# LayerNorm statistics moved from ScalarE to VectorE, in a new software-pipelined order, in a gated cross-attention block

## The chip, the cores and the metric

The kernel runs on one core of one Trainium2 chip. The metric is the device time of one execution in microseconds (us). The kernel before was timed three times: the median is 2017.43 us (2016.87 to 2022.02). The profile is of one further execution of it.

The engines are PE (TensorE, matrix products and transposes), DVE (VectorE), ACT (ScalarE), POOL (GpSimd) and SP (SyncE, which here only issues transfers). Each runs its own list of instructions in order and waits for the others by semaphores.

## The reference: what is computed

128 sequences of 128 tokens and 256 features go through a cross-attention with 16 heads of 16 features, and then through a gated feed-forward layer of width 704 whose inputs and weights are rounded to FP4 in blocks of 16 values. Both sublayers read a normalised input, and both are scaled by the tanh of a gate and added to their input:

```
def _layernorm(x, axis=-1, eps=1e-05):
    m = mean(x); v = var(x)
    return (x - m) / sqrt(v + eps)

x = x + tanh(g_xattn) * attention(_layernorm(x), ctx, ctx, W_q, b_q, ..., W_o, b_o)
x = x + tanh(g_ffn)   * ffn(_layernorm(x), w_gate, w_up, w_down)

ffn:  gate = fp4(x) @ fp4(w_gate).T ; y = fp4(x) @ fp4(w_up).T
      h = silu(gate) * y ;  out = fp4(h) @ fp4(w_down).T
fp4(x), per 16 values:  scale = max(|x|) / 6 ; nearest of 0, .5, 1, 1.5, 2, 3, 4, 6 times sign and scale
```

The mean and the variance are taken over the 256 features of a token, once on x and once on x1, the output of the attention sublayer.

## The kernel before, in words

**Tiling.** Two sequences make a group, so there are 64 groups of 256 tokens. Tokens lie on the 128 partitions, one sequence beside the other, so a group of x is a tile of 128x2x256 values. All weights stay in SBUF. Every float32 product is made of three products of fp32r parts: a high part that ACT copies out of PSUM (`high`, `hidden_high`) and a low part that DVE makes as PSUM minus the high part (`low_part`, `hidden_low`).

**Pipeline.** The work of a group is cut into steps, and each engine has one list of steps, written out by hand, that it runs once in each iteration of `for it in range(ITERS)`. `group(it, n)` says that a step in iteration `it` works on group `it - n`. So the lists are a software pipeline: in one iteration PE transposes the normalised input of one group, makes scores of another, and the down product of a third. `DEPTH`, here 8, is the number of iterations beyond the 64 groups in which the pipeline fills and drains. There is no scheduler: what stands in a list runs in that order, and an engine that waits for one step holds up all that stands behind it.

**What connects the engines.** Every result in PSUM that isn't a score or a value goes through a ring of four banks. `RING` lists the 20 uses of a group's iteration in the order in which PE writes them. `wait_bank` makes PE wait, ahead of use n, until the reader of use n-4 is done. The score bank is read by `row_max` on DVE (L783), and PE waits for it with `max_ready` before it writes the next scores.

**The two norms.** ACT makes the sums: `sums` (L564) passes each of the two sequences of a group through `Identity` with an accumulator, and `squares` (L570) passes them through `Square` with minus the mean as bias. Each of the two is followed by a read of the accumulator. POOL makes minus the mean (`minus_mean`, L429) between them and then, in `scale_of_squares`, the variance plus epsilon (L434), its power of -0.5 (L437) and the shift (L439). ACT applies scale and shift (`normalise`, L556). This happens for x (semaphores `ln1`, `ln1_scale`) and for x1 (`ln2`, `ln2_scale`), which DVE's `residual` (L800) has made just before.

**The FP4 rounding.** DVE does it in ten steps, `quantise` with `which` 0 to 9, on the normalised x1 (`quantise_x`, tiles qx) and on the hidden layer (`quantise_h`, tiles qh and h): block maximum (L713), scale (on POOL, `block_scale`, L475), reciprocal (L717), product (L719), a bit operation (L722), two on the exponent (L724, L726), an addition and a subtraction (L728, L730), and the product with the scale (L732). The steps stand between other work in DVE's list.

**POOL** further splits q and k into bfloat16 parts (`split_1` L443, `split_2` L447), splits the row maxima (`split_max`), multiplies gate and up (`product_A` L467, `product_C` L471) and adds the output bias (`add_bias` L480).

Of the kernel before, what the change touches and what calls it, by code (L numbers as in the profile page):

```python
# [5 lines left out]
P = 128  # L6
ALU = mybir.AluOpType
ACT = mybir.ActivationFunctionType
# [10 lines left out]
DEPTH = 8  # L19
# [18 lines left out]
def flamingo_block(nc, x, ctx_tokens, g_xattn, g_ffn, w_q, b_q, w_k, b_k, w_v, b_v, w_o, b_o, w_gate, w_up, w_down, out):  # L38
# [14 lines left out]
    with ExitStack() as ctx:  # L53
# [16 lines left out]
        minus_half = sb("minus_half", [P, 2])  # L70
        bq_t = sb("bq_t", [P, KD])
# [16 lines left out]
        sum1 = sb("sum1", [P, BATCHES])  # L88
        squares1 = sb("squares1", [P, BATCHES])
# [4 lines left out]
        sum2 = sb("sum2", [P, BATCHES])  # L94
        squares2 = sb("squares2", [P, BATCHES])
# [121 lines left out]
        def group(it, behind):  # L217
# [5 lines left out]
        RING = [(1, xnT_lo, 1, 1),  # L223
                (6, gu_read, 4, 3),
                (6, gu_act, 8, 6),
                (1, cT_lo, 1, 1),
                (6, gu_read, 4, 4),
                (1, qf_ready, 4, 4),
                (8, o_ready, 1, 1),
                (7, hqT_lo, 4, 1),  # L230
                (7, hqT_lo, 4, 2),
                (4, attn_ready, 2, 1),
                (1, kf_ready, 4, 4),
                (4, attn_ready, 2, 2),
                (5, xqT_lo, 1, 1),
                (1, v_ready, 1, 1),
                (7, hqT_lo, 4, 4),
# [3 lines left out]
                (4, x1_ready, 1, 1),  # L241
                (5, gu_read, 4, 2)]
        XNT, GU3, GU4, CT, GU5, QP, DN, HT0, HT1, OT0, KP, OT1, XQT, VP, HT2, AT, GU0, GU1, OP, GU2 = range(20)
# [60 lines left out]
        def _(sp):  # L304
# [79 lines left out]
            for it in range(ITERS):  # L384
                if (g := group(it, 0)) is not None:
                    load_x(g)
                if (g := group(it, 2)) is not None:
                    send_k(g, 0)
                if (g := group(it, 0)) is not None:
                    load_c(g)  # L390
                if (g := group(it, 2)) is not None:
                    send_k(g, 1)
                if (g := group(it, 2)) is not None:
                    send_q(g, 1)
                if (g := group(it, 2)) is not None:
                    send_q(g, 2)
                if (g := group(it, 2)) is not None:
                    send_k(g, 2)
                if (g := group(it, 2)) is not None:
                    load_ops(g)  # L400
                if (g := group(it, 1)) is not None:
                    send_q(g, 0)
                if (g := group(it, 8)) is not None:
                    store(g)
                if (g := group(it, 4)) is not None:
                    load_residual(g)
# [759 lines left out]
```

## Time and profile before

| | kernel before |
|---|---|
| median of three runs | 2017.43 us (2016.87 to 2022.02) |
| profiled execution | 2021.09 us |
| its span, first to last instruction | 2019.3 us |
| mean granted TensorE clock | 0.973 of full speed |
| PE busy | 1888.7 us, 94% |
| DVE busy | 1787.1 us, 89% |
| ACT busy | 1470.7 us, 73% |
| POOL busy | 1179.9 us, 58% |

Busy time is the time in which an engine had at least one instruction in work. The shares are over the whole span, with a set-up at its start, in which the weights are rounded and transposed; the first iteration's sums on ACT start at 57.0 us. What counts for the pipeline are the shares in the middle of the span.

### The profile page before, as it was taken

What the parts mean: (1) busy time and instruction counts of PE and PEld (TensorE: products, weight loads), DVE (VectorE), ACT (ScalarE), POOL (GpSimd) and SP (SyncE); (2) the same over time, 40 slices, a digit from 0 to 9 for tenths busy, and PEclk for the clock granted to TensorE, in tenths of its full rate; (3) what the DMA queues carried; (4) which work ended last, traced back from release to release, by engine and by line L of the source; (5) the groups of instructions that cost most, each with busy time, mean ns of one, the idle gap of its engine ahead of it and who ended that gap; (6) DMA issues with size and microseconds to landing.
All of it is one profiled execution on the core that took longest, in us unless ns stands there. A gap on an engine that the chain in (4) does not pass through costs nothing.

```text
span 2019.3 us, 50508 instructions
## 1 busy us (share of the span) xinstructions
PE 1888.7 (94%) x18232; PEld 1632.6 (81%) x18232; DVE 1787.1 (89%) x2606; ACT 1470.7 (73%) x3861; POOL 1179.9 (58%) x1740
## 2 busy tenths in 40 slices
PE   1568999999999999999999999999999999999996
PEld 1457888888888888888888888888888888888876
DVE  6236999999999999999999999999999999999997
ACT  1567877777877777777778777777777787777652
POOL 2235665666566666656666666666566656666551
PEclk6788999999999999999999999999999999999998
DMA  2465555455545555554555455545555554555300
GB/s 87 102 126 117 116 121 121 119 116 118 126 112 121 119 123 115 119 125 116 117 119 126 109 124 119 126 112 118 125 118 115 119 126 112 123 117 115 80 23 22
DMA packets 206471, 226.33 MB, mean 112 GB/s; under 512 B 27280, under 2 KB 193680, under 8 KB 193936
## 3 DMA queue, kind: packets, MB, share of 16 engines
q1 hardware_dynamic: 199696, 221.53, 48.2%
q8 instruction: 147, 2.41, 0.6%
q10 hardware_dynamic: 6528, 1.57, 0.4%
q14 instruction: 100, 0.82, 0.2%
HBM read 154.34 MB, written 67.11 MB: 110 GB/s over the span
## 4 chain that ended last, share of the span: by engine, by line
PE 71%; DVE 22%; DMA 2%; ACT 2%; issue 2%; SPq 1%; POOL 0%; ACTq 0%; DVEq 0%; POOLq 0%
PE ring L892 49%; PE ring L914 6%; PE s_bank L989 4%; PE st_bank L959 4%; DVE hqT L736 4%; PE pv_bank L977 4%; DVE qx_c L726 3%; DVE x L806 2%; DVE xn L732 2%; DVE xn L719 2%; PE ring L1009 2%; PE ring L932 1%; DVE qx_v L722 1%; DMA qs<-mT 1%; DVE qx_v L728 1%
## 5 line engine op out<-in xcount | busy, mean ns | idle before, releaser
L892 PE MATMUL ring<-wguT,xqT 128*128 128x512 f32 (+1 forms) x2304 | 581.2, 388 | 0.7 <-DVE xqT L736 0.7
L892 PEld LDWEIGHTS ring<-wguT,xqT 128*128 128x128 f32 x2304 | 401.3, 190 | 48.3 <-DVE xqT L736 1.9
L616 ACT ACTIVATE pr<-st_bank 128x512 f32<-128x512 f32 x512 | 307.1, 600 | 149.0 <-PE st_bank L959 147.2
L783 DVE TENSOR_REDUCE mneg<-s_bank 128x8 f32<-128x1024 f32 x256 | 310.1, 1211 | 53.0 <-PE s_bank L989 53.0
L429 POOL TENSOR_SCALAR neg<-sum 128x2 f32<-128x2 f32 x128 | 114.8, 897 | 255.1 <-ACT xn L564 250.5
L892 PE MATMUL ring<-wdT,hqT 128*128 128x256 f32 x1920 | 252.2, 284 | 0.0
L892 PEld LDWEIGHTS ring<-wdT,hqT 128*128 128x128 f32 x1920 | 240.2, 190 | 0.0
L959 PE MATMUL st_bank<-qs,ks 99*128 99x128 bf16 x2048 | 204.1, 222 | 17.5 <-DMA qs<-mT 12.2
L467 POOL TENSOR_TENSOR h<-u,yh 128x512 f32<-128x512 f32 x128 | 170.8, 1335 | 46.0 <-issue 41.9
L959 PEld LDWEIGHTS st_bank<-qs,ks 99*128 99x128 bf16 x2048 | 124.9, 99 | 78.0 <-issue 52.9
L989 PE MATMUL s_bank<-ks,qs 96*128 96x128 bf16 x2048 | 159.4, 221 | 10.3 <-DMA ks<-k_scr 8.5
L977 PE MATMUL pv_bank<-pr,va 128*32 128x128 f32 x4096 | 166.3, 280 | 0.5 <-ACT mT L581 0.5
L719 DVE SCALAR_TENSOR_TENSOR h<-h,qh_r 128x1408 f32<-128x1408 f32 x66 | 164.7, 2496 | 0.1
L599 ACT ACTIVATE u<-ring 128x192 f32<-128x192 f32 x128 | 42.4, 331 | 160.9 <-PE ring L892 107.6
L989 PEld LDWEIGHTS s_bank<-ks,qs 96*128 96x128 bf16 x2048 | 129.9, 99 | 30.1 <-issue 17.6
L736 DVE TENSOR_TENSOR hqT<-ring,hqT 128x512 fp32r<-128x512 f32 (+2 forms) x256 | 134.6, 547 | 22.0 <-ACT hqT L610 20.9
L977 PEld LDWEIGHTS pv_bank<-pr,va 128*32 128x32 f32 x4096 | 96.9, 109 | 46.6 <-issue 24.2
L437 POOL TENSOR_TENSOR rstd<-var_e,minus_half 128x2 f32<-128x2 f32 x128 | 116.5, 910 | 19.5 <-POOL var_e L434 0.9
L608 ACT ACTIVATE hqT<-ring 128x512 fp32r<-128x512 f32 (+2 forms) x256 | 110.5, 487 | 21.5 <-PE ring L1009 20.2
L447 POOL TENSOR_TENSOR qparts<-qf,qparts 128x512 bf16<-128x512 f32 x64 | 74.5, 1163 | 88.0 <-ACT qparts L550 88.0
L443 POOL TENSOR_TENSOR kf<-kf,kparts 128x512 f32<-128x512 f32 x64 | 74.4, 1162 | 84.6 <-ACT kf L545 84.6
L713 DVE TENSOR_REDUCE qh_amax<-h 128x88 f32<-128x1408 f32 x66 | 106.2, 1610 | 16.5 <-DMA gf<-in_g_ffn_dram 16.5
(135 smaller groups left out, 4759.3 us busy)
## 6 DMA issues: line engine op xcount, KB each, us to landing
ks<-k_scr SPq DMA_DIRECT2D x384, 128.0 KB, 6.8
q_scr<-qparts SPq DMA_DIRECT2D x384, 64.0 KB
k_scr<-kparts SPq DMA_DIRECT2D x384, 64.0 KB
qs<-q_scr SPq DMA_DIRECT2D x64, 384.0 KB, 4.7
x_in<-in_x_dram SPq DMA_DIRECT2D x64, 256.0 KB, 3.0
c_in<-in_ctx_dram SPq DMA_DIRECT2D x64, 256.0 KB, 2.9
qs<-q_scr SPq DMA_DIRECT2D x64, 256.0 KB, 5.3
x<-in_x_dram SPq DMA_DIRECT2D x64, 256.0 KB, 2.7
```

The costliest lines, as they stand in the source:

```text
L429: nc.gpsimd.tensor_scalar(minus[:], sums[:], -1.0 / D, None, ALU.mult).then_inc(steps, 1)
L437: nc.gpsimd.tensor_tensor(rs[:], var[:], minus_half[:], ALU.pow).then_inc(steps, 1)
L467: nc.gpsimd.tensor_tensor(h[:, g % 2, b, 0:WIDE], u[:, 0:WIDE], yh[:, 0:WIDE], ALU.mult).then_inc(h_ready, 1)
L616: nc.scalar.activation(pr[:, n % PR_BUFS], st_bank[:].rearrange("p (h t) -> p h t", h=4), ACT.Exp).then_inc(p_ready, 1)
L719: ins = dve.scalar_tensor_tensor(out=blocks(buf), in0=blocks(buf), scalar=TIE_DOWN, in1=wide(q["r"][:]), op0=ALU.mult, op1=ALU.mult)
L736: dve.tensor_tensor(lo, psum, hi.bitcast(F32), ALU.subtract).then_inc(done, 1)
L783: dve.tensor_reduce(mneg[:, b, 8 * (i % 2):8 * (i % 2) + 8], s_bank[:].rearrange("p j (h t) -> p (j h) t", t=SEQ), AX.X, ALU.max, negate=T ...
L892: ins = pe.matmul(dst, lhs[a][k], rhs[b][k], start=(first and k == 0 and i == 0), stop=(k == n - 1 and i == 2))
L914: ins = pe.transpose(bank(use)[:, k * TOK + b * SEQ:k * TOK + (b + 1) * SEQ], src[:, b, k * P:(k + 1) * P], ident[:])
L959: ins = pe.matmul(st_bank[:, i * SEQ:(i + 1) * SEQ], ks[0:SCORE_ROWS + MAX_ROWS, e, hd, b * SEQ:(b + 1) * SEQ], qs[0:SCORE_ROWS + MAX_ROWS ...
L977: ins = pe.matmul(pv_bank[32 * i:32 * i + 32, q4 * SEQ:(q4 + 1) * SEQ], va[:, g % VA_BUFS, b, 4 * q4 + i, :], pr[:, (8 * g + q) % PR_BUFS, ...
L989: ins = pe.matmul(s_bank[:, q % 2, i * SEQ:(i + 1) * SEQ], qs[0:SCORE_ROWS, e, hd, b * SEQ:(b + 1) * SEQ], ks[0:SCORE_ROWS, e, hd, b * SEQ ...
```

## The change

ACT loses `sums` and `squares` with their accumulator reads. DVE gets two steps in their place: `statistics` makes six numbers of each sequence with `bn_stats` over its 256 features, and `aggregate` turns these into mean and variance with `bn_aggr`. Both are done for x and for x1, that is eight instructions in an iteration. On POOL, `minus_mean` and `scale_of_squares` become one step, `scale_and_shift`, with four instructions: variance plus epsilon, minus the mean, the power, the shift. The old pair had the same four instructions in two places of the list.

The lists of all five engines and `RING` are in another order, and `DEPTH` is 9. No other step's instructions differ.

```diff
-DEPTH = 8
+DEPTH = 9
...
+            def scale_and_shift(g, aggregated, steps, mean_var, var, minus, rs, sh, applied):
+
+                pool.wait_ge(aggregated, 4 * g + 4)
+                nc.gpsimd.tensor_scalar(var[:], mean_var[:, :, 1], LN_EPS, None, ALU.add).then_inc(steps, 1)
+                nc.gpsimd.tensor_tensor(minus[:], mean_var[:, :, 0], minus_one[:], ALU.mult).then_inc(steps, 1)
                 wait_from(pool, applied, 2 * g)
                 pool.wait_ge(steps, 4 * g + 2)
                 nc.gpsimd.tensor_tensor(rs[:], var[:], minus_half[:], ALU.pow).then_inc(steps, 1)
...
-            def sums(g, x, scrap, total, summed, steps, transposed):
-                wait_from(act, steps, 4 * (g - 1) + 1)
-                wait_from(act, transposed, g)
-                for b in range(BATCHES):
-                    nc.scalar.activation(scrap[:, b], x[:, b], ACT.Identity, accum_out=total[:, b:b + 1]).then_inc(summed, 1)
-            def squares(g, x, scrap, total, minus, summed, steps):
-                act.wait_ge(steps, 4 * g + 1)
-                for b in range(BATCHES):
-                    nc.scalar.activation(scrap[:, b], x[:, b], ACT.Square, bias=minus[:, b:b + 1], accum_out=total[:, b:b + 1])\
-                        .then_inc(summed, 1)
...
+            def statistics(src, st, steps, g):
+                wait_from(dve, steps, 4 * g)
+                for b in range(BATCHES):
+                    dve.bn_stats(st[:, b], src[:, b]).then_inc(steps, 1)
+
+            def aggregate(st, mean_var, steps, scaled, g):
+                dve.wait_ge(steps, 4 * g + 2)
+                wait_from(dve, scaled, 4 * g)
+                for b in range(BATCHES):
+                    dve.bn_aggr(mean_var[:, b], st[:, b]).then_inc(steps, 1)
...
+            def statistics_x1(g):
+                dve.wait_ge(x1_ready, g + 1)
+                statistics(x1[:, g % X1_BUFS], stats2, ln2, g)
+                aggregate(stats2, mv2, ln2, ln2_scale, g)
```

The ring of PSUM banks now begins at another use, and some uses have changed places:

```diff
-        XNT, GU3, GU4, CT, GU5, QP, DN, HT0, HT1, OT0, KP, OT1, XQT, VP, HT2, AT, GU0, GU1, OP, GU2 = range(20)
+        HT2, GU2, GU3, GU4, XNT, DN, CT, HT0, QP, GU5, HT1, OT0, KP, XQT, OT1, VP, AT, GU0, GU1, OP = range(20)
```

In DVE's list, the place around the step `residual` (tile x from ring and tx). Here u is the gate's tile, mneg the row maxima, h, qh_v and qh_c the rounding of the hidden layer. Before, in the middle of the run:

```order
L717 RECIPROCAL qh_r<-qh_s 128x88
L762 SCALAR_TENSOR_TENSOR u<-u,ring 128x512
L783 TENSOR_REDUCE mneg<-s_bank 128x8
L719 SCALAR_TENSOR_TENSOR h<-h,qh_r 128x1408
L800 SCALAR_TENSOR_TENSOR x<-ring,tx,x 128x512
L722 TENSOR_SCALAR qh_v<-h 128x1408
L783 TENSOR_REDUCE mneg<-s_bank 128x8
```

The same place now:

```order
L690 SCALAR_TENSOR_TENSOR h<-h,qh_r 128x1408
L707 TENSOR_TENSOR aT<-ring,aT 128x512
L744 SCALAR_TENSOR_TENSOR u<-u,ring 128x512
L765 TENSOR_REDUCE mneg<-s_bank 128x8
L693 TENSOR_SCALAR qh_v<-h 128x1408
L786 SCALAR_TENSOR_TENSOR x<-ring,tx,x 128x512
L725 BN_STATS stats<-x_in 128x6 x2
L725 BN_STATS stats<-x 128x6 x2
L731 BN_AGGR mv<-stats 128x2 x2
L695 TENSOR_SCALAR qh_c<-qh_v 128x1408
L765 TENSOR_REDUCE mneg<-s_bank 128x8
```

Six new instructions stand behind `residual`; the other two, the aggregation for x, stand later in the list. The product on h has moved ahead of the low part of aT and of the gate.

In POOL's list, from the rounding scale of the hidden layer (qh_s) to the numbers of the second norm. Before:

```order
L475 TENSOR_SCALAR qh_s<-qh_amax 128x88
L480 TENSOR_TENSOR x<-x,bo_t 128x512
L447 TENSOR_TENSOR kparts<-kf,kparts 128x512
L467 TENSOR_TENSOR h<-u,yh 128x512
L429 TENSOR_SCALAR neg<-sum 128x2
L454 CAST mparts<-mneg 128x16
```

And now:

```order
L474 TENSOR_SCALAR qh_s<-qh_amax 128x88
L442 TENSOR_TENSOR kf<-kf,kparts 128x512
L479 TENSOR_TENSOR x<-x,bo_t 128x512
L446 TENSOR_TENSOR kparts<-kf,kparts 128x512
L466 TENSOR_TENSOR h<-u,yh 128x512
L432 TENSOR_SCALAR var_e<-mv 128x2
L433 TENSOR_TENSOR neg<-mv,minus_one 128x2
L436 TENSOR_TENSOR rstd<-var_e,minus_half 128x2
L438 TENSOR_TENSOR shift<-neg,rstd 128x2
L453 CAST mparts<-mneg 128x16
```

The first split of k (kf) now stands between the rounding scale and the bias, and the four small instructions of the norm follow one another, where minus the mean stood ahead of the split of the maxima and the other three behind it.

## Rows read from the trace of the kernel before

**Rows 1.** The page: busy shares, and the chain that ended last.

```profile
PE 1888.7 (94%) x18232; PEld 1632.6 (81%) x18232; DVE 1787.1 (89%) x2606; ACT 1470.7 (73%) x3861; POOL 1179.9 (58%) x1740
...
PE 71%; DVE 22%; DMA 2%; ACT 2%; issue 2%; SPq 1%; POOL 0%; ACTq 0%; DVEq 0%; POOLq 0%
```

**Rows 2.** Busy time by engine in stretches of ten iterations, us from the start.

```profile
core 0: us, PE busy (x) PEld busy (x) DVE busy (x) ACT busy (x) POOL busy (x), PEclk, DMA share, GB/s
500.00:789.40 289.40, 286.11 (x2816) 247.04 (x2815) 269.65 (x398) 225.38 (x594) 181.03 (x269) 1.00 0.54 120
789.40:1078.80 289.40, 286.59 (x2816) 247.64 (x2815) 270.06 (x398) 224.94 (x593) 181.09 (x268) 1.00 0.52 119
```

**Rows 3.** Instructions by line: count, min/median/max ns, first and last start.

```profile
L732 DVE TENSOR_TENSOR xn<-qx_v,qx_s x64: 691/693/1536, 154.7 to 1977.7; 128x512 f32<-128x512 bf16 x64
```

**Rows 4.** Waits of DVE, 500 to 1947 us: total, times, longest.

```profile
DVE x L806 <- PE ring L892: 58.7, 48, 1.2
DVE hqT L736 <- ACT hqT L610: 17.5, 48, 0.4
```

**Rows 5.** Instructions by line, DVE reductions and the smallest of its steps.

```profile
L713 DVE TENSOR_REDUCE qh_amax<-h x66: 1607/1610/1620, 16.5 to 1997.8; 128x88 f32<-128x1408 f32 x66
L713 DVE TENSOR_REDUCE qx_amax<-xn x64: 673/674/690, 149.5 to 1970.1; 128x32 f32<-128x512 f32 x64
...
L773 DVE RECIPROCAL rden<-ring x128: 245/249/258, 127.1 to 1957.3; 128x16 f32<-128x16 f32 x128
```

**Rows 6.** Timeline of DVE: start us, duration us, instruction.

```profile
1004.83 0.25 DVE L773 RECIPROCAL rden<-ring 128x16 f32<-128x16 f32 x1
1005.18 0.42 DVE L776 TENSOR_TENSOR attn<-ring,rden 128x256 f32<-128x256 f32 x1
...
1023.67 0.68 DVE L713 TENSOR_REDUCE qx_amax<-xn 128x32 f32<-128x512 f32 x1
1024.26 0.68 DVE L736 TENSOR_TENSOR cT<-ring,cT 128x512 fp32r<-128x512 f32 x1
```

**Rows 7.** Instructions by line: the two DVE steps with two usual durations.

```profile
L719 DVE SCALAR_TENSOR_TENSOR h<-h,qh_r x66: 1604/2604/2617, 19.2 to 2000.8; 128x1408 f32<-128x1408 f32 x66
...
L726 DVE TENSOR_SCALAR qx_c<-qx_c x64: 293/1139/1139, 152.6 to 1975.5; 128x512 bf16<-128x512 bf16 x64
```

**Rows 8.** Timeline of DVE and POOL at three places of one iteration.

```profile
1000.86 1.31 POOL L443 TENSOR_TENSOR qf<-qf,qparts 128x512 f32<-128x512 f32 x1
...
1001.18 1.14 DVE L726 TENSOR_SCALAR qx_c<-qx_c 128x512 bf16<-128x512 bf16 x1
...
1013.31 1.29 POOL L467 TENSOR_TENSOR h<-u,yh 128x512 f32<-128x512 f32 x1 [0.66 <-issue]
1013.48 2.60 DVE L719 SCALAR_TENSOR_TENSOR h<-h,qh_r 128x1408 f32<-128x1408 f32 x1
...
1024.84 1.73 POOL L429 TENSOR_SCALAR neg<-sum 128x2 f32<-128x2 f32 x1
1024.86 1.61 DVE L732 TENSOR_TENSOR h<-qh_v,qh_s 128x1408 f32<-128x1408 bf16 x1
```

**Rows 9.** Instructions by line: the first split of k on POOL.

```profile
L443 POOL TENSOR_TENSOR kf<-kf,kparts x64: 1153/1162/1172, 71.7 to 1881.6; 128x512 f32<-128x512 f32 x64
```

**Rows 10.** Instructions by line: ACT's squares of x1, and their accumulator reads.

```profile
L570 ACT ACTIVATE xn<-x,neg x128: 495/502/523, 145.2 to 1966.9; 128x256 f32<-128x256 f32 x128
L570 ACT ACTIVATION_READ_ACCUMULATOR xn<-x,neg x128: 187/194/206, 145.6 to 1967.3; 128x1 f32 x128
```

**Rows 11.** Instructions by line: POOL's numbers of the norm, and ACT's normalisation.

```profile
L434 POOL TENSOR_SCALAR var_e<-squares x128: 192/193/633, 59.5 to 1967.6; 128x2 f32<-128x2 f32 x128
...
L437 POOL TENSOR_TENSOR rstd<-var_e,minus_half x128: 708/924/1305, 59.8 to 1967.9; 128x2 f32<-128x2 f32 x128
...
L439 POOL TENSOR_TENSOR shift<-neg,rstd x128: 196/332/800, 60.6 to 1968.7; 128x2 f32<-128x2 f32 x128
...
L556 ACT ACTIVATE xn<-x,shift,rstd x128: 586/612/620, 148.4 to 1969.4; 128x256 f32<-128x256 f32 x128
```

More of the change, by code:

```diff
@@ L482, in _ @@
             for it in range(ITERS):
+                if (g := group(it, 5)) is not None:
+                    scale_and_shift(g, ln2, ln2_scale, mv2, var_e2, neg2, rstd2, shift2, xn2_ready)
+                if (g := group(it, 3)) is not None:
+                    split_max(g, 0)
                 if (g := group(it, 6)) is not None:
@@ L486, in _ @@
                     block_scale(qx, xq_steps, g)
-                if (g := group(it, 0)) is not None:
-                    minus_mean(g, sum1, neg, ln1, ln1_scale)
                 if (g := group(it, 6)) is not None:
                     product_A(g, 1)
+                if (g := group(it, 0)) is not None:
+                    scale_and_shift(g, ln1, ln1_scale, mv, var_e, neg, rstd, shift, xn_ready)
+                if (g := group(it, 1)) is not None:
+                    split_1(qf, qparts, q_split, g, qf_ready)
                 if (g := group(it, 6)) is not None:
@@ L504, in _ @@
                     block_scale(qh, hq_steps, g)
+                if (g := group(it, 1)) is not None:
+                    split_1(kf, kparts, k_split, g, kf_ready)
                 if (g := group(it, 4)) is not None:
@@ L794, in quantise_h, with statistics_x @@
                 quantise(h[:, g % 2].rearrange("p b f -> p (b f)"), qh, hq_steps, STEPS * g, which)
+            def statistics_x(g):
+                dve.wait_ge(x_loaded[g % 2], 16 * (g // 2) + 16)
+                statistics(x_in[:, g % 2], stats, ln1, g)
             def residual(g):
@@ L820, in _ @@
                 if (g := group(it, 7)) is not None:
-                    quantise_h(g, 6)
+                    quantise_h(g, 7)
+                if (g := group(it, 5)) is not None:
+                    quantise_x(g, 0)
+                if (g := group(it, 7)) is not None:
+                    quantise_h(g, 8)
                 if (g := group(it, 6)) is not None:
@@ L878, in _ @@
                 if (g := group(it, 2)) is not None:
-                    row_max(g, 1)
-                if (g := group(it, 6)) is not None:
-                    quantise_h(g, 3)
-                if (g := group(it, 4)) is not None:
-                    residual(g)
+                    row_max(g, 0)
         @block.tensor
@@ L1060, in _ @@
             for it in range(ITERS):
-                if (g := group(it, 1)) is not None:
-                    xn_T(g, it)
+                if (g := group(it, 8)) is not None:
+                    hidden_T(g, 2, it)
+                if (g := group(it, 4)) is not None:
+                    scores_T(g, 3)
+                if (g := group(it, 4)) is not None:
+                    values(g, 0)
+                if (g := group(it, 3)) is not None:
+                    scores(g, 1)
+                if (g := group(it, 6)) is not None:
+                    gate_up(g, 2, it)
                 if (g := group(it, 6)) is not None:
@@ L1067, in _ @@
                 if (g := group(it, 4)) is not None:
-                    scores_T(g, 5)
+                    scores_T(g, 4)
+                if (g := group(it, 3)) is not None:
+                    scores(g, 2)
                 if (g := group(it, 6)) is not None:
```

282 lines of the change are left out of this document (126 added, 156 removed).

## The prediction

> **What bounds the kernel now.** I read the page first. PE is busy for 94% of the span, DVE for 89%, and the chain that ended last lies 71% on PE and 22% on DVE [rows 1]. These are averages with filling and draining in them, so next I read stretches of the middle. One iteration takes 28.94 us: the last rounding step on x1 runs 64 times, its starts lie from 154.7 to 1977.7, and (1977.7 - 154.7) / 63 = 28.94 [rows 3]. In ten iterations (289.40 us) PE is busy for 286.1 to 286.6 us at full granted clock, DVE for 269.7 to 270.1, ACT for 225, POOL for 181 [rows 2]. Per iteration PE has 28.66 us of work and 0.28 us idle. The reader is to see that this kernel is PE-bound with almost nothing left to win on PE, and that DVE stands right behind it.
>
> How close DVE is, its waits tell. Between 500 and 1947 us it waits 58.7 us for the down product and 17.5 us for a copy on ACT [rows 4]. Both happened 48 times, so once an iteration: 1.22 + 0.37 = 1.59 us. The rest, 28.94 - 1.59 = **27.35 us, is DVE's occupied time per iteration**; it is above its busy 27.0 us because of short gaps between dependent steps.
>
> Not all of the 27.35 is work. The product on h usually takes 2604 ns, at least 1604; the small step on qx_c 1139 ns, at least 293 [rows 7]. The timeline shows why: the first started 0.17 us after a POOL product of 1.29 us and ended 1.6 us after that one was over; the second started 0.32 us into a POOL subtraction and ended only after it [rows 8]. In the other direction POOL's tiny neg takes 1.73 us while DVE's product on h runs beside it [rows 8]. So a DVE and a POOL instruction lock each other out, and DVE pays 1.00 + 0.85 = 1.85 us per iteration for it. DVE's pure occupation is 27.35 - 1.85 = 25.5 us. The Trainium skill (SBUF: State Buffer, "Who interferes with whom") says that the two share a read and write port pair as an exclusive lock, held for a whole instruction, taken by DVE where it has two SBUF inputs or runs a two-port mode; the trace agrees with it. By the same rule a one-input statistic never waits for POOL, which would take nothing from the sum below; DVE's reductions bear that out, with 1607 to 1620 ns in all 66 cases [rows 5].
>
> **The change part by part.**
>
> *ACT loses eight passes and eight accumulator reads.* A square takes 0.50 us and its read 0.19 [rows 10]; 8 x 0.69 = at most 5.5 us per iteration. ACT is idle for 6.4 us of every 28.9 already [rows 2], and PE's waits in the middle are not for it. I cost this at 0 gain for the middle.
>
> *DVE gains four bn_stats and four bn_aggr.* Neither is in the trace. The block maximum of 1408 values takes 1.610 us and that of 512 takes 0.674 [rows 5], so 1.045 ns for a value; for 256 values that is 0.41 us. Two independent DVE instructions start closer than their durations: 0.59 us for one of 0.68 [rows 6], so 0.09 less. One bn_stats occupies 0.32 us, four 1.28. For bn_aggr the nearest row is the reciprocal of 16 values, 0.249 us [rows 5]; four times 0.17 us occupied is 0.68, and the aggregate of x1 waits for its own statistics, 0.10 us as from the reciprocal to its product (1005.18 - 1004.83 - 0.25) [rows 6]. **Sum 2.1 us.** Bounds: if only the values counted, 4 x 0.27 + 4 x 0.07 = 1.4; if a bn_stats costs like a reduction of 512 values and a bn_aggr like an unhidden reciprocal of 16 with its gap, 4 x 0.59 + 4 x 0.35 = 3.8. I take 2.1 since the reciprocal and the reduction are the nearest rows. The Trainium skill (VectorE: DVE Perf Modes, "The TRN2 errata") speaks against cutting work like this: a DVE instruction on SBUF pays a fixed term of about 150 cycles however small it is. By it the eight would cost an estimated 4 x 0.42 + 4 x 0.16 = 2.3 us where none overlaps; the rows give a fixed part of 0.14 us (0.674 - 512 x 0.001045), which agrees.
>
> *The port lock in the new order.* I laid DVE's and POOL's lists along PE's, each step with its duration. The blocks of before need not stay: the small qx steps come just about when POOL gets the first split of q. The product on h still falls into a crowded place: kf is split at about its start, then come the bias and the second split of k. DVE can be caught by the rest of one POOL instruction, up to 1.16 us (split of k) [rows 9] or 1.3 (product) [rows 8]. The first bit operation on h (qh_v) can be caught by the second split or the gate product. I count 0.3 us for the product on h, 0.6 for the bit operation, 0.2 for short ones, and half of one split of q, 0.4 to 0.5. Sum **1.5 us**, in place of 1.85. Bounds: 0.3 (only short ones) and 3.0 (three whole ones).
>
> *The second norm is closer to its reader.* Behind the aggregation of x1 stand on POOL 0.19 + 0.2 + 0.92 + 0.33 us and on ACT 2 x 0.55 us [rows 11], with five hand-overs of about 0.1: 3.3 us. On DVE, between aggregation and the block maximum that reads the result, stand six steps. At 1.045 ns per value and 0.05 us occupied beside it they are an estimated 1.12 (row maximum, 1024 values), 0.64 (low part, two times 256) and 0.25 (gate product, 192); a bf16 addition of 1408 at half of that per value is 0.79, two steps of qh at a quarter 0.42 each (0.293 us for 512 values shows the quarter [rows 7]): 3.6 us. So it fits by 0.3 us. But two of those DVE steps lock POOL out. I add 0.3 us of DVE idle time. While ACT waits for it, the next gate and exponential are queued behind it on ACT, but PE needs those over 2 us later. The old waits of DVE, 1.59 us, go: in the new list the result step stands well behind the down product.
>
> *POOL and SP.* POOL has 18.1 of 28.9 us of work [rows 2] and the same instructions, so nothing ends on it but the lock. The transfers are the same in number; the loads of c and the sends of q have moved behind others in SP's list, but each still lies some 10 us ahead of its reader. I cost it at 0, and at 3 us per iteration if a load came late; no middle wait for a transfer stands among PE's waits now.
>
> *Filling and draining.* DEPTH 9 adds an iteration, but the lists also begin at another use of the ring, and the down product, still 8 iterations behind the load of x, stays in the first half of its iteration. I count 0 +- 10 us.
>
> **The sum.** DVE: 25.5 + 2.1 + 1.5 + 0.3 = 29.4 us per iteration. PE still has 28.66. DVE is now the longer one, and the iteration takes 29.4 instead of 28.94: +0.46 us. All stages run from about 227 us to about 1930 us, so 59 times: +27 us. The profiled execution had 2021.1 us, so it becomes 2048; the median shown is 3.7 us lower, so **2044 us**. For 0.3% (6 us), which is what a measurement of this kernel can tell from no change, 0.1 us per iteration is enough.
>
> **The rivals.**
>
> *A: DVE fits below PE.* With 1.4 to 2.0 us for the statistics and 0.3 to 0.8 for locks, DVE has 27.2 to 28.3 us and PE binds again. Its 0.28 us of idle time is all that can go; with 0.2 of it 59 times, -12 us: 2006. For it: DVE's 1.85 us of lock is lost time that an order can avoid, and DVE's two waits end. Against it: 14 DVE steps per iteration can be caught, and POOL is busy for six tenths of the time.
>
> *B: the two nearly balance.* DVE at 28.8 to 29.0 gives what it was, 2012 to 2023, about 2018. For it: only 0.4 us of my sum separate it.
>
> *C: the second norm comes late and DVE stands idle (slower).* Its place is qx_amax, its price what POOL is kept out by DVE. One lock as long as that on neg, 1.73 instead of 0.24 us [rows 8], overruns the 0.3 us of room by 1.2. Then DVE takes 29.4 - 0.3 + 1.2 = 30.3 us: +1.36 x 59 = 80, so 2097. It decides from the point at which the chain from bn_aggr to the normalised x1 takes over 3.6 us.
>
> *D: the statistics cost their upper bound.* 3.8 instead of 2.1: 31.1 us, +127 us, 2145. The fixed part of the rows speaks against it.
>
> **How the numbers follow.** Forecast 0.50 (2025 to 2065), A 0.20, B 0.14, C 0.12, D 0.04. Faster by over 0.3%: A and a little of B, 0.21. Within: most of B, 0.13. Slower: the forecast, C, D, 0.66. The range leaves out D, the upper part of C and the lower half of A: 2006 to 2086. The forecast's own range is 2025 to 2065.
>
> **What would show it.** In the changed profile, in the middle: DVE busy for over 99% of a stretch and PE for about 97.5%; an iteration of 29.4 us; PE waits for DVE rows (row maxima, low parts) that it did not have; bn_stats near 0.41 us and bn_aggr near 0.25. The product on h at 1.6 to 2.6 us and qh_v above 0.88 show the locks. For C a wait of DVE's qx_amax for ACT. It is wrong if DVE keeps more than 0.5 us of idle time at an iteration of 28.9 us or less, or if PE's waits are for ACT, POOL or a transfer.

## The result, and the profile after

The changed kernel takes 1953.14 us (median of four, 1951.71 to 1954.39) against 2018.88 us before in the same comparison. The ratio is 0.967, with a 95% interval of 0.9656 to 0.969. It is 3.3% faster. Forecast were 2044 us and a slower kernel; the measured time lies below the whole range.

First the page of the changed kernel, to be held against [rows 1]: busy time, share and instructions by engine, then the chain that ended last.

```profile
PE 1841.9 (94%) x18232; PEld 1643.3 (84%) x18232; DVE 1806.2 (93%) x3118; ACT 1262.9 (65%) x2837; POOL 1283.2 (66%) x1741
...
PE 88%; DVE 6%; DMA 2%; issue 1%; ACT 1%; POOL 1%; SPq 0%; ACTq 0%; POOLq 0%; DVEq 0%
```

PE runs the same 18232 matmuls, yet its busy time fell by 46.8 us. That can't be if busy time were work. The chain has changed its nature: before, 22% of it lay on DVE, now 6%.

Then stretches of the middle, of the same length as in [rows 2]; columns as there.

```profile
core 0: us, PE busy (x) PEld busy (x) DVE busy (x) ACT busy (x) POOL busy (x), PEclk, DMA share, GB/s
789.40:1078.80 289.40, 289.40 (x2952) 259.54 (x2949) 284.48 (x498) 202.78 (x458) 206.90 (x282) 1.00 0.59 124
```

In the same 289.40 us PE now runs 2952 matmuls instead of 2816 (2927 to 2952 in the four such stretches from 500 us on). The iteration's length, by the same step as in [rows 3]:

```profile
L703 DVE TENSOR_TENSOR xn<-qx_v,qx_s x64: 680/684/691, 155.0 to 1906.8; 128x512 f32<-128x512 bf16 x64
```

(1906.8 - 155.0) / 63 = **27.81 us, where it was 28.94**. 63 x 1.13 = 71 us, which is more than the whole gain of 66 us. The rest went back at the end: from the last of these steps to the end of the span it was 2019.3 - 1977.7 = 41.6 us and is 45.8.

Both are averages over the whole run, and they are too short for the middle: while the pipeline drains, the last four intervals between these steps take only 21.6 to 27.2 us. From the first such start after 500 us to the first one after 1800 us it is 507.13 to 1822.12 in 45 iterations before, **29.22 us**, and 514.63 to 1802.97 in 46 after, **28.01 us**: 1.21 us less. What happens inside one iteration has to add up to these two numbers. So the 289.40 us of [rows 2] are not ten iterations but 9.9, and the prediction's figures per iteration are about 1% too small. PE was busy for 286.59 / 289.40 x 29.22 = 28.94 us of an iteration, not 28.66.

The new DVE instructions and the ones that the port lock still catches (count: min/median/max ns):

```profile
L725 DVE BATCH_NORM_STATS2 stats<-x_in x128: 405/412/427, 55.3 to 1758.5; 128x6 f32<-128x256 f32 x128
...
L731 DVE BATCH_NORM_AGGREGATE mv<-stats x256: 137/154/184, 56.1 to 1893.7; 128x2 f32<-128x6 f32 x128
...
L690 DVE SCALAR_TENSOR_TENSOR h<-h,qh_r x66: 1624/1926/2077, 18.1 to 1931.2; 128x1408 f32<-128x1408 f32 x66
...
L697 DVE TENSOR_SCALAR qx_c<-qx_c x64: 293/294/295, 151.3 to 1904.3; 128x512 bf16<-128x512 bf16 x64
...
L701 DVE TENSOR_TENSOR qh_v<-qh_v,qh_c x67: 882/1141/1192, 22.7 to 1936.3; 128x1408 bf16<-128x1408 bf16 x67
```

The product on h (L690) is held for 0.3 us instead of 1.0, the step on qx_c not at all (1139 ns before, [rows 7]), one subtraction for 0.26 us. POOL pays in its place. In this stretch of the changed kernel's timeline (start, duration, instruction), POOL's product of 1.3 us takes 2.61 beside DVE's last rounding step on h (L703):

```profile
1009.43 1.61 DVE L703 TENSOR_TENSOR h<-qh_v,qh_s 128x1408 f32<-128x1408 bf16 x1
...
1009.60 2.61 POOL L466 TENSOR_TENSOR h<-u,yh 128x512 f32<-128x512 f32 x1 [0.49 <-DVE u L744]
```

The bias addition on POOL, at most 1.30 us long before, now has a median of 2.68. The lock still exists; the new order makes POOL lose most of the collisions.

**What set the old 28.94 us.** The trace of before already holds the answer, in a view that the prediction read only as shares: the chain of waits in order of time. One iteration of it and the start of the next, DVE's part and the borders of PE's part (start, length, what):

```profile
1000.86 0.30 DVE qx_c L724
...
1001.18 1.14 DVE qx_c L726
1002.32 0.60 DVE hqT L736
...
1004.22 0.70 DVE xn L732
1004.92 0.04 issue
1004.97 0.66 PE ring L914 x4
...
1026.38 1.81 PE ring L892 x15
1028.20 0.02 issue
1028.22 0.75 DVE x L806
...
1033.43 0.70 DVE xn L732
...
1034.18 0.66 PE ring L914 x4
```

The last rounding step on x1 (L732) lets PE transpose xn2 at 1004.97. PE then works to the end of the down product at 1028.20: 23.23 us. DVE waits for that, runs `result` (L806) at 1028.22, and only behind it come the other rounding steps of the next x1, whose last one ends at 1034.13: 5.91 us. With hand-overs of 0.02 and 0.05 us the sum is 29.21, and 29.21 us lie between the two starts of the transposes (1004.97 and 1034.18): a **loop through two engines** that is as long as the iteration of the middle. 1.14 us of it is the step on qx_c that POOL holds. Neither PE's own work nor DVE's own load is the bound. DVE's 1.22 us of idle time for the down product [rows 4] was the loop seen from DVE's side; from PE's side it is this wait, over 500 to 1947 us (total, times, longest):

```profile
PE ring L914 <- DVE xn L732: 9.0, 45, 1.1
```

PE's "0.28 us idle" hid its waits. In the timeline of before the transposes of xn2 need 0.44 us where nothing holds them, and 0.79 us pass before the next product can start:

```profile
1004.19 0.61 PE L989 MATMUL s_bank<-ks,qs 96*128 96x128 bf16 x8
1004.97 0.66 PE L914 MATMUL ring<-ident,xn 128*128 128x128 f32 x4 [0.17 <-DVE xn L732]
1005.76 1.66 PE L892 MATMUL ring<-wvT,cT 128*128 128x256 f32 x12
```

And the same place after:

```profile
1020.71 0.60 PE L911 MATMUL ring<-ident,xn 128*128 128x128 f32 x4
1021.14 0.39 PE L956 MATMUL st_bank<-qs,ks 99*128 99x128 bf16 x4
```

From start to start it is 0.78 + 0.79 us against 0.45 + 0.43 (scores and transposes of after, the former 1023.25 to 1023.70), so 0.7 of the 1.2 us stands in this one place. PE's matmuls overlap, and the ends are modelled: a wait of a few tenths disappears in busy time. The Trainium skill (Trainium Kernel Development and Optimization, "Performance Expectations") calls matmul busy time a bad measure for that reason, and the busy share of weight loads a good one. The rows agree: weight loads were busy for 247.6 of 289.4 us before [rows 2] and are for 259.5 now, while their time per iteration of the middle is 25.0 and 25.1 us.

In the changed kernel this loop has time to spare at both hand-overs:

```profile
1010.80 1.94 PE L889 MATMUL ring<-wdT,hqT 128*128 128x256 f32 x15
...
1014.45 0.74 DVE L797 SCALAR_TENSOR_TENSOR x<-ring,tf,x 128x512 f32<-128x512 f32 x1
...
1018.76 0.68 DVE L703 TENSOR_TENSOR xn<-qx_v,qx_s 128x512 f32<-128x512 bf16 x1
```

The down product ends at 1012.74, and `result` (L797) starts 1.71 us later. The last rounding step ends at 1019.44, and the transposes of xn2 start 1.27 us later, at 1020.71. With 3 us to spare the loop no longer sets the pace.

### The profile page after: what moved, and what is told of

Its sections match the earlier page's. It is cut to its first block, busy times and chain, and to the rows that moved or that the text cites. A ratio compares the mean times of both kernels' runs of the same rounds, so it can differ in the third digit from the quotient of the medians.

```text
span 1952.6 us, 50123 instructions
## 1 busy us (share of the span) xinstructions
PE 1841.9 (94%) x18232; PEld 1643.3 (84%) x18232; DVE 1806.2 (93%) x3118; ACT 1262.9 (65%) x2837; POOL 1283.2 (66%) x1741
## 4 chain that ended last, share of the span: by engine, by line
PE 88%; DVE 6%; DMA 2%; issue 1%; ACT 1%; POOL 1%; SPq 0%; ACTq 0%; POOLq 0%; DVEq 0%
PE ring L889 54%; PE pv_bank L974 7%; PE st_bank L956 6%; PE s_bank L986 6%; PE ring L911 6%; PE ring L1006 4%; PE ring L939 3%; PE ring L929 2%; DMA qs<-mT 1%; DVE mneg L765 1%; DVE qh_amax L684 1%; DVE h L690 0%; DVE h L703 0%; PE pv_bank L946 0%; DVE qh_v L701 0%
## 5 line engine op out<-in xcount | busy, mean ns | idle before, releaser
L889 PE MATMUL ring<-wguT,xqT 128*128 128x512 f32 (+1 forms) x2304 | 556.9, 387 | 3.8 <-DVE x L797 2.1
L889 PEld LDWEIGHTS ring<-wguT,xqT 128*128 128x128 f32 x2304 | 410.0, 191 | 55.4 <-DVE x L797 2.6
L466 POOL TENSOR_TENSOR h<-u,yh 128x512 f32<-128x512 f32 x128 | 247.0, 1930 | 125.2 <-PE ring L1006 89.2
L956 PEld LDWEIGHTS st_bank<-qs,ks 99*128 99x128 bf16 x2048 | 139.7, 98 | 48.3 <-issue 25.2
L432 POOL TENSOR_SCALAR var_e<-mv 128x2 f32<-128x2 f32 x128 | 60.9, 476 | 166.8 <-DVE mv L731 166.7
L479 POOL TENSOR_TENSOR x<-x,bo_t 128x512 f32<-128x512 f32 x64 | 164.3, 2567 | 0.2
L442 POOL TENSOR_TENSOR qf<-qf,qparts 128x512 f32<-128x512 f32 x64 | 78.0, 1218 | 123.9 <-ACT qf L540 123.9
L470 POOL TENSOR_TENSOR h<-u,yh 128x192 f32<-128x192 f32 x128 | 101.7, 795 | 70.1 <-DVE u L749 70.1
L690 DVE SCALAR_TENSOR_TENSOR h<-h,qh_r 128x1408 f32<-128x1408 f32 x66 | 126.1, 1911 | 2.2
L1006 PE MATMUL ring<-ident,h 128*128 128x128 f32 (+1 forms) x768 | 115.8, 274 | 1.7 <-DVE h L703 1.7
```

Source lines behind the costliest of these rows:

```text
L466: nc.gpsimd.tensor_tensor(h[:, g % 2, b, 0:WIDE], u[:, 0:WIDE], yh[:, 0:WIDE], ALU.mult).then_inc(h_ready, 1)
L479: nc.gpsimd.tensor_tensor(x1[:, r], x1[:, r], bo_t[:].unsqueeze(1).broadcast_to([P, BATCHES, D]), ALU.add).then_inc(xb_ready, 1)
L690: ins = dve.scalar_tensor_tensor(out=blocks(buf), in0=blocks(buf), scalar=TIE_DOWN, in1=wide(q["r"][:]), op0=ALU.mult, op1=ALU.mult)
L889: ins = pe.matmul(dst, lhs[a][k], rhs[b][k], start=(first and k == 0 and i == 0), stop=(k == n - 1 and i == 2))
L956: ins = pe.matmul(st_bank[:, i * SEQ:(i + 1) * SEQ], ks[0:SCORE_ROWS + MAX_ROWS, e, hd, b * SEQ:(b + 1) * SEQ], qs[0:SCORE_ROWS + MAX_ROWS ...
L1006: ins = pe.transpose(bank(HT_USE[c])[0:w, col:col + SEQ], h[:, g % 2, b, k * P:k * P + w], ident[:])
```

## The experiments

All times are medians against the kernel before on the same chip. An iteration is (last - first) / 63 of the last rounding step on x1 in the run's own trace, as the expectations have it (28.94 before, 27.81 after); "in the middle" is the mean from its first start after 500 us to its first after 1800 us (29.22 before, 28.01 after). The code cuts leave out the `if (g := group(...))` lines and show `...` for arguments.

**1. One DVE step later, in the old kernel.**

```diff
-                    result(g)
                     quantise_x(g, 3)
                     quantise_x(g, 4)
+                    result(g)
```

> The kernel before with one change in DVE's list: the step result (the one that waits for the down product) stands behind the third and fourth rounding steps of x1 instead of ahead of them. Theory L (a loop through two engines sets the 28.94 us): from the transpose of xn2 to the end of the down product PE takes 23.15 us, then DVE takes 5.63 us from result to the last rounding step of x1, with 0.16 us of hand-overs. Moving two steps (1.14 us) into DVE's wait of 1.22 us shortens the loop by as much, down to the next bound, which the changed kernel puts at 27.8 us: 0.9 to 1.1 us per iteration, 55 to 70 us, so 1950 to 1965 us. Theory P (PE has 28.66 us of work per iteration, as its busy time says): at most 0.28 us per iteration, so 2000 us or more.

Measured: 2005.55 us, ratio 0.9915 (0.9898 to 0.9931), an iteration of 28.63 us, 28.86 in the middle. A gain of 0.36 us in the middle, not 1.1. The three steps in the run (count: min/median/max ns), and the shares of its chain:

```profile
L719 DVE SCALAR_TENSOR_TENSOR xn<-xn,qx_r x64: 691/1340/1483, 152.7 to 1954.8; 128x512 f32<-128x512 f32 x64
L722 DVE TENSOR_SCALAR qx_v<-xn x64: 427/703/707, 153.4 to 1956.3; 128x512 uint16<-128x512 uint16 x64
L726 DVE TENSOR_SCALAR qx_c<-qx_c x64: 293/294/1310, 154.2 to 1957.9; 128x512 bf16<-128x512 bf16 x64
...
PE 50%; DVE 27%; ACT 12%; issue 6%; DMA 2%; ACTq 2%; SPq 1%; POOL 0%; DVEq 0%; POOLq 0%
```

The two moved steps now run beside POOL's products and take 1.34 us for 0.68 and 0.70 for 0.43, but the step on qx_c is free of the lock in most iterations: 0.29 us for 1.14. So the lock does not account for the missing gain. DVE no longer waits for the down product in the middle, so the loop of result is no longer the longest; the chain now lies 12% on ACT, where it was 2% [rows 1]. Another bound, less than 0.4 us below the first, holds this run; experiment 7 reads it. The move alone falsifies "PE has 28.66 us of work" only weakly (0.36 against at most 0.28 us), and it fell short of the loop's forecast.

**2. The statistics alone, in the old order.** DVE makes them, POOL's step is one; order and DEPTH otherwise as before.

```diff
+                    statistics_x(g)          # behind quantise_h(g, 7)
+                    aggregate(stats, mv, ln1, ln1_scale, g)   # behind row_max(g, 3)
                     residual(g)
+                    statistics_x1(g)
```

> The kernel before in its old order and depth, with the statistics on VectorE: those of x behind step 7 of the hidden rounding, their aggregation behind the fourth row maximum, those of x1 with their aggregation behind residual, POOL's four instructions in one step. Theory L: 1.8 us more for DVE against 1.59 us of idle time, outside the loop's DVE part; DVE then has 27.35 + 1.8 = 29.15 us and the kernel is 10 to 30 us slower, 2028 to 2048. Theory S (the statistics' place is what gains, by freeing ScalarE of 5.5 us): 1955 to 1975 us.

Measured: 2058.14 us, ratio 1.0173 (1.0158 to 1.0188), 29.60 us per iteration, 29.88 in the middle. Slower, and above the range of theory L, which had it right only in direction; experiment 7 shows why. Theory S falls: the place of the statistics is not what gains.

**3 and 4. Less work for DVE, after and before.** Steps 5 to 8 of the hidden rounding on 16 columns.

```diff
                 v, c = q["v"], q["c"]
+                fv, fc = v, c
+                if cut:                      # set for the hidden layer only
+                    v, c = v[:, 0:16], c[:, 0:16]
```

> The changed kernel with the rounding steps 5 to 8 of the hidden layer done on 16 of 1408 columns only, so the rounding of the rest is left out; DVE has about 2.0 us less per iteration. If PE sets the 27.8 us of the changed kernel: 1945 to 1955 us, no change. If DVE sets them (its own steps add up to 27.7): PE's floor shows, which may be anything down to 26.5 us, so 1870 to 1935 us.

Measured: 1948.14 us, ratio 0.9624 (0.9602 to 0.9647), 27.78 us per iteration, 28.03 in the middle. The changed kernel has 27.81 and 28.01: two us of DVE work less per iteration take nothing off the middle. The median lies 0.5% below the changed kernel's, but the single executions spread from 1940.99 to 1951.55 us; the profiled one (1951.55) is 2.8 us faster than the profiled one of the changed kernel.

> The kernel before with the same cut: rounding steps 5 to 8 of the hidden layer on 16 of 1408 columns, the rest left out, some 2.0 us less for DVE per iteration. These steps lie outside the DVE part of the loop. Theory L: the loop stays 28.94 us, DVE only waits longer for the down product, 2008 to 2018 us. Theory D (DVE's total load holds the old kernel back, directly or through PE): down by 1 us per iteration, about 1950 us. Theory P: no change as well, at most 12 us.

Measured: 2012.83 us, ratio 0.9948 (0.9932 to 0.9964), 28.82 us, 29.13 in the middle. DVE's waits in the middle of that run (total, times, longest):

```profile
DVE x L809 <- PE ring L895: 64.1, 46, 1.4
DVE qx_amax L716 <- ACT xn L556: 43.8, 46, 1.0
DVE mneg L786 <- PE s_bank L992: 35.6, 46, 0.8
```

DVE got 2 us of idle time, and the iteration of the middle lost 0.1. DVE's load did not hold the old kernel back; theory D falls.

**5. The new order with both statistics on ScalarE.** Placed by hand in ACT's new list.

```diff
+                    sums(g, x1, ...)       # ahead of gate_up_C(g, 0)
+                    squares(g, x1, ...)    # behind it
+                    sums(g, x_in, ...)     # behind high(xnT)
+                    squares(g, x_in, ...)  # behind take_mT(g, 0)
```

> The changed kernel's order and depth, but with the statistics on ScalarE as before: sums of x1 ahead of the first small gate, its squares behind it; sums of x behind the high part of xn, its squares behind the first copy of the maxima. Theory O (the order gives the gain, VectorE only has to fit): PE's 27.8 us stay the bound, 1950 to 1965 us. Theory V (the second norm's longer chain on ScalarE and GpSimd, 3 us more than with VectorE, comes late for the rounding of x1): an iteration of 28.5 us or more, 1990 us or more.

Measured: 2139.49 us, ratio 1.0577 (1.0562 to 1.0593), 30.75 us, 31.05 in the middle. DVE's waits in it:

```profile
DVE qx_amax L718 <- ACT xn L559: 120.4, 44, 3.0
```

The second norm is 2.7 us late for each block maximum. With the passes in these places the new order is slower than the old one, and so were the statistics in the old order (experiment 2): the gain is not the sum of one part from each. Only this one placement on ScalarE was tried, so it isn't shown that none would do; the 2.7 us say that the new order leaves the second norm less time than the longer chain needs.

**6. POOL's split of q later, in the old kernel.**

```diff
-                    split_1(qf, qparts, q_split, g, qf_ready)
                     scale_of_squares(g, squares1, ...)
+                    split_1(qf, qparts, q_split, g, qf_ready)
```

> The kernel before with one change in GpSimd's list: the first split of q stands behind the three small instructions of the first norm instead of ahead of them. Theory L (loop plus lock): GpSimd no longer holds VectorE's step on qx_c, which falls from 1.14 to 0.29 us; it lies in the loop's VectorE part, so an iteration takes 28.94 - 0.85 = 28.1 us, 50 us less, 1965 to 1985 us. Theory W (VectorE's idle time takes whatever is saved there, since it waits for the down product anyway): no change, 2015 to 2023 us.

Measured: 2004.34 us, ratio 0.9911 (0.9896 to 0.9926), 28.67 us, 28.84 in the middle. The step on qx_c did fall to 0.29 us (median). The gain shows that its lock lies on the path, but 0.38 us came of 0.85; ACT has 13% of this run's chain.

**7. Both moves.**

> The kernel before with both moves: result behind the third and fourth rounding steps of x1, and the first split of q later on GpSimd. Theory L: the lock on qx_c (1.3 us there) goes too, the other locks of the first move stay (0.66 on xn, 0.3 on qx_v), so 28.63 - 0.9 = 27.8 us, about PE's floor: 1945 to 1965 us. Theory N (a bound of about 28.6 us of the old order other than this loop, as the first move alone suggests): 1995 to 2005 us.

Measured: 2005.5 us, ratio 0.9918 (0.9902 to 0.9934), 28.67 us, 28.83 in the middle. The same as each of them alone: theory N holds. The chain of waits of this run goes another way (start, length, what):

```profile
999.84 0.74 DVE hqT L736 x2
...
1009.40 0.27 DVE u L767
...
1009.81 0.63 PE ring L914 x4
...
1020.89 1.63 PE ring L892 x12
...
1022.92 0.47 ACT kparts L545
1023.39 0.73 ACT kf L545 x2
...
1024.76 0.73 ACTq L584
...
1026.09 0.62 ACT qparts L550
...
1027.61 0.63 ACT hqT L608 x2
1028.27 0.38 ACT hqT L610
1028.68 0.75 DVE hqT L736 x2
...
1032.30 2.30 DVE h L719
```

A second loop: PE's product for k, some 6 us of ScalarE (with the issue of the transfer for the row of maxima), then DVE from the low part of the hidden layer over its product on h, 0.8 us of it lock, past `residual` and a row maximum to the gate's small product (L767), which frees a bank of the ring for PE's transposes (1009.81). From 999.84 to 1028.68 it is 28.84 us, only 0.4 us shorter than the first. The chains of experiments 1 and 6 run over the same pieces of ScalarE, and the three runs have 28.83 to 28.86 us in the middle.

It also explains experiment 2. There the statistics of x1 stand right behind `residual`, that is inside this second loop, and its chain shows them there, from 1001.04 to 1002.10 us. 28.83 + 1.06 = 29.89; measured were 29.88. So it was this loop, and not DVE's load, that made the statistics cost 0.7 us in the old order.

**8. More work for DVE, in the changed kernel.** Two bn_stats more.

```diff
+                for b in range(BATCHES):
+                    dve.bn_stats(extra[:, b], x_in[:, g % 2, b])
                 statistics(x_in[:, g % 2], stats, ln1, g)
```

> The changed kernel with two more bn_stats of x per iteration into a tile that nobody reads: 0.66 us more for VectorE, which is busy 27.3 of 27.8 us. Theory F (PE sets the pace, VectorE has 0.1 to 0.5 us left): VectorE becomes the bound, an iteration of 28.0 to 28.4 us, 1965 to 1990 us. Theory B (VectorE is already the bound): the full 0.66 us, 1994 us or more. If VectorE had more than 0.7 us left: no change, 1953 us.

Measured: 1969.17 us, ratio 0.9742 (0.9724 to 0.9761), 28.06 us, 28.29 in the middle. Of 0.66 us more, 0.28 show. The lock on the product on h fell by 0.15 us at the same time (median 1774 ns for 1926), so DVE had 0.2 to 0.4 us of room: it is close behind, but not the bound.

**9 and 10. A third move, alone and with the two.**

```diff
-                    row_max(g, 1)
                     quantise_h(g, 3)
+                    row_max(g, 1)
```

> The kernel before with both moves of the earlier run and a third: in VectorE's list the product on h stands ahead of the second row maximum instead of behind it, so that it starts before GpSimd's gate product and is no longer held by it (0.78 us in the run with both moves). Theory M (the old order holds a second loop of the same length: PE, ScalarE's copies up to the hidden layer's high part, then VectorE from its low part over the product on h to the gate's product that frees a bank, and PE again): that loop loses up to 0.78 us too, an iteration of 27.9 to 28.3 us, 1960 to 1985 us. Theory R (something outside VectorE, such as ScalarE's work, sets 28.6 us): no change against both moves, 2000 to 2008 us.

> The kernel before with the third move alone. Theory M: the first loop stays at 28.94 us, so no gain though VectorE loses 1 us of lock: 2014 to 2024 us. Theory D (VectorE's load sets the old time): about 1 us per iteration less, 1960 us.

Measured: three moves 2015.64 us, ratio 0.9966 (0.9951 to 0.9982), 28.87 us, 28.99 in the middle; the third alone 2016.83 us, ratio 0.9974 (0.996 to 0.9989), 28.87 us, 29.15 in the middle. Alone it did what theory M says; within the first loop the lock only changed its place, from qx_c (0.29 us for 1.14) to qx_v (1.27 for 0.43). With the others it cost 0.2 us: the product on h lost 0.45 us of lock, but the row maximum behind it came later than PE's next scores wanted it.

```profile
PE s_bank L989 <- DVE mneg L783: 23.5, 46, 0.6
```

**11. The new order with only the statistics of x on ScalarE.**

> The changed kernel with the statistics of x back on ScalarE and those of x1 left on VectorE. Theory C1 (only the second norm's statistics must be fast in the new order, because VectorE's next step on x1 waits for them): PE's 27.8 us stay, 1948 to 1958 us, with ScalarE 2.7 us per iteration fuller and VectorE 0.8 us emptier. Theory C2 (ScalarE in the new order has no room for sums wherever they stand): 1980 us or more, a part of the 2139 us of the version with both on ScalarE.

Measured: 1977.04 us, ratio 0.9768 (0.9741 to 0.9795), 28.12 us, 28.36 in the middle. Neither: most of the gain is there, so it is the second norm whose place matters; but 0.3 us per iteration are lost.

**12. ScalarE's copies in another order**, on top of both moves.

```diff
-                    second_part(kf, kparts, k_split, g)
-                    take_v(g)
                     hidden_high(g, 2)
                     high(aT[0][:], AT, ...)
+                    take_v(g)
+                    second_part(kf, kparts, k_split, g)
```

> The kernel before with both moves (result later, first split of q later) and ScalarE's list changed at one place: the last high part of the hidden layer and the high part of aT stand ahead of the second part of k and of the copy of v, instead of behind them. In the run with both moves the chain of waits went over these copies: PE's product for k, ScalarE's project, exponential, row of maxima, the two second parts, v, the hidden layer's high part, then VectorE from the low part on. Theory M2 (this second loop sets the 28.63 to 28.7 us left after the first is loosened): about 0.65 us goes from it, an iteration of 28.0 to 28.2 us, 1962 to 1980 us. Theory R2 (another bound of about 28.6 us): 1998 to 2008 us.

Measured: 2034.11 us, ratio 1.0067 (1.0047 to 1.0087), 29.04 us, 29.25 in the middle. A miss for both theories: it became slower. Its chain of waits runs over PE's later transposes of h, 0.25 us of waiting between ScalarE's copies, the gate's tanh and DVE:

```profile
1013.26 0.63 ACT kparts L550
1013.89 0.49 ACT pr L616
1014.38 0.49 ACT u L590
```

The copies moved forward had to wait for PE, and the gate behind them came later. A third path, no shorter than the second loop.

**13. The old kernel without statistics.** Both norms with constants.

> The kernel before, in its order, with the passes and accumulator reads of both norms left out (mean and variance are constants): ScalarE has 5.4 us per iteration less and VectorE nothing more. Theory S (ScalarE's statistics held the old kernel back, directly or by delaying others): 1960 to 1985 us. Theory L (the loop of PE and VectorE from result to xn2 sets 28.94 us, ScalarE's relief lies outside): 2005 to 2020 us.

Measured: 2013.35 us, ratio 0.9956 (0.9939 to 0.9973), 28.94 us per iteration and 29.22 in the middle, the old values to the hundredth, and 71% PE and 22% DVE in the chain as before. A stretch of the middle, columns as in [rows 2]:

```profile
789.40:1078.80 289.40, 286.42 (x2806) 247.70 (x2806) 270.10 (x397) 196.68 (x436) 190.67 (x267) 1.00 0.52 119
```

ACT is busy for 196.7 us of it instead of 224.9, 2.8 us per iteration less. The 5.4 of the expectation (5.5 in the prediction) add passes and reads that overlap: two squares started 0.49 us apart, with the first one's read between them. ScalarE's statistics were no part of the old bound. The 0.4% lies in the filling: the first of the steps starts at 145.0 us where it was 154.7.

**14. The changed kernel without the statistics of x.**

> The changed kernel with the statistics of x left out on every engine (constants instead), those of x1 as they are: VectorE has 0.9 us less than in the changed kernel, ScalarE 2.7 us less than where it made the sums of x (1977 us). Theory F (PE's 27.8 us are the floor of this order, and ScalarE's passes for x cost 0.3 us per iteration by delaying its copies): 1945 to 1955 us. Theory G (what cost 0.3 us there was not ScalarE's load but the later numbers of the first norm on GpSimd, or something else): also about 1950 us for GpSimd, as the numbers are early here, but 1965 us or more if it is something else.

Measured: 1950.33 us, ratio 0.9637 (0.9612 to 0.9661), 27.88 us per iteration, 28.04 in the middle. As in experiment 3, relief leaves it where it is. So 28.0 us in the middle (27.8 on average) are the floor of this order as far as DVE's load goes. In experiment 11 it was therefore ScalarE's passes or the later numbers on POOL that cost 0.3 us; the two are not told apart.

## Why the prediction was wrong, point by point

*PE has 28.66 us of work and 0.28 us of idle time.* This step failed, and with it the lower end of everything. PE can run the iteration in 27.8 us on average, 28.0 in the middle (experiments 3 and 14 stay there whatever DVE has to do), where its busy time before was 28.94 us of 29.22: it lost 1.21 us to waits and showed 0.28 of them. Rival A, which had the sign right, was priced from the same floor: 2006 us, 53 us too high.

*DVE stands right behind PE, its idle time is 1.59 us.* The waits are read rightly, what they mean was not (and the iteration of the middle is 29.22, so DVE was occupied for 27.6 us and not 27.35). The 1.22 us for the down product belonged to a loop: PE waited for DVE at xn2, DVE for PE at result. "PE-bound with nothing left" and "DVE at 27.35 of 28.94" are both true of an engine's load and both miss the bound. The prediction quoted 22% DVE in the chain [rows 1] and didn't ask where it lay. Experiments 8 (room in DVE), 4 and 13 (relief of DVE or ACT takes about half a per cent off the old kernel) show it.

*The statistics cost 2.1 us.* The term measured 1.74 us: from 1001.88 to 1003.47 in the changed timeline for six instructions, and 0.15 for the two others. bn_stats was forecast at 0.41 us and takes 0.41; bn_aggr was forecast at 0.25 and takes 0.15. Four bn_stats occupy 1.43 us (forecast 1.28), four bn_aggr 0.31 (forecast 0.78 with the gap). The mechanism held, the size of the small one was too high.

*Locks 1.5 us.* They are 0.6: 0.3 on the product on h, exactly as laid out, 0.26 on a subtraction, 0 on the bit operation for which I had put 0.6, and 0 on the qx steps for which I had put 0.4 to 0.5. POOL's second split of k (start 999.23) ends within DVE's row maximum, ahead of the bit operation.

*Second norm: 0.3 us of DVE idle time.* It fits, with no wait of DVE's block maximum to be found. Experiment 5 shows that the danger which rival C names was real: with a chain from residual to the block maximum that is 1.7 us longer (1001.00 to 1008.62 against 1001.22 to 1007.18 in the two timelines) the kernel is at 2139 us.

*The sum.* With measured terms it is 25.5 + 1.7 + 0.6 = 27.8 us against an average iteration of 27.81; with the middle's 29.22 in place of 28.94 both sides are 0.2 to 0.3 us longer. It was 1.6 us too high at 29.4, of which 0.9 come from the locks, 0.4 from the statistics, 0.3 from the idle time. Even the right sum would have given only 28.7 us with the floor that I had read for PE. The two misses are separate: DVE's sum made the forecast a slower kernel, PE's floor would have hidden the gain even with DVE's sum right. In the old order the same statistics give 29.60 us (experiment 2), close to the forecast 29.4; that is chance, since there the second loop and not DVE's load sets the time (experiment 7).

*POOL, SP and filling at 0.* Right within some 5 us: draining took 4.2 us more.

*What would show it wrong* was named as an iteration of 28.9 us or less with more than 0.5 us of DVE idle time. The iteration came, the idle time was 0.48 us of 28.01: by the letter this sign did not appear, though the forecast was wrong. The sign for a DVE bound was PE at 97.5% busy; PE at 100% and DVE at 98% is what came.

What stays open: which of the new order's differences removes which loop. Three single moves in the old order gave 0.9% at most, and two of the combinations were worse. The first two loops are shown by their chains, and that the first one has time to spare now by the timeline; for the second loop this wasn't read. That no other one lies between 28.8 and 28.0 us wasn't tested. Nor is it shown that 28.0 us is PE's work alone: in experiments 8 and 11 the chain of the middle is made of PE pieces only as well, and the iterations are 0.3 us longer. No version tried is faster than the changed kernel beyond what leaves out part of the computation.

## What to carry to other kernels

Where engines hand work round in a software pipeline, follow the chain of waits through one whole iteration and add up its pieces before you add up any engine's load: the iteration's length is the longest loop, and each engine's idle time may be that loop seen from one side. Take PE's floor from starts of matmul groups where nothing waits, not from busy time. When one loop is found, look for the next ones before pricing a fix: here a second one lay 0.4 us below the first and a third came up with the next move, so single moves gave 0.1 to 0.4 us, and only the new order with the short statistics gave 1.2 us. Take the iteration's length from the middle of the run too: an average from the first to the last group was 0.3 us short here, as much as the idle time that was read from it.

## What the runs showed of the hardware

- At a matmul busy share of 99% PE showed 0.28 us of idle time where it lost 1.2 us of an iteration of 29.2; the share of weight loads, 85.6% before and 89.7% after, told of it.
- bn_stats over 256 values takes 0.41 us and two follow each other at 0.33; bn_aggr takes 0.15 us, less than the reciprocal of 16 values from PSUM at 0.25.
- Who loses a collision between DVE and POOL is a matter of tenths: POOL's product started 0.17 us ahead of DVE's product on h before and took 1.29 us, with DVE held for 1.00; after, the same product started 0.17 us behind DVE's last rounding step on h and took 2.61 us, with DVE not held.
- Moving two small DVE steps ahead of `result` made them 1.34 and 0.70 us long instead of 0.68 and 0.43, and took a third from 1.14 to 0.29 us (medians).
